# Second attention recomputed with keys on partitions: exponents written where the value products read them, running maxima from a product of their own

### What is the reference?

```python
def _L0_attn_b_ref(x, Wq, Wkv_down, Wk_up, Wv_up, Wo):      # N_HEADS 8, HEAD_DIM 32, KV_LRANK 64
    b, t, _ = x.shape
    q = (x @ Wq.T).reshape(b, t, N_HEADS, HEAD_DIM)
    kv_latent = x @ Wkv_down.T
    k = (kv_latent @ Wk_up.T).reshape(b, t, N_HEADS, HEAD_DIM)
    v = (kv_latent @ Wv_up.T).reshape(b, t, N_HEADS, HEAD_DIM)
    scores = jnp.einsum('bqhd,bkhd->bhqk', q, k) * HEAD_DIM ** (-0.5)
    attn = jax.nn.softmax(scores, axis=-1)
    out = jnp.einsum('bhqk,bkhd->bqhd', attn, v)
    return out.reshape(b, t, N_HEADS * HEAD_DIM) @ Wo.T
...
x = x + _L0_attn_a_ref(_layernorm(x), ...)
x = x + _L0_ffn_ref(_layernorm(x), ...)
x = x + _L0_attn_b_ref(_layernorm(x), ...)
x = x + _L0_ffn_ref(_layernorm(x), ...)
```

### What does the change do?

Everything in `attend_b` is written anew (the old body is the listing above; the new one is below, blank lines left out). The unit stays one head and 512 queries. First TensorE computes each tile's scores with queries on partitions only for the maximum (`rate`), into two PSUM buffers that VectorE reduces. ScalarE scales the four maxima by 1/64 into float16, four products with an identity spread them along the columns (`spread_max`), and ScalarE copies that row block into rows 96 to 127 of q. Rows 96 to 127 of k hold the constant 2, so that the next product of k and q gives the scores with keys on partitions and the maximum already taken off (`scores`, eight blocks of 128 keys by 512 queries, in three single banks). ScalarE's exponent writes each block to SBUF as float32, where the value products of one unit later read it. The row sums come from products with a block of ones, after GpSimd has added the blocks in pairs; ScalarE copies one bank with outputs and sums out, VectorE takes the reciprocal and GpSimd multiplies.

The transposes, the copies of transposed blocks, the float16 parts and the DMA transposes are gone. v stays in SBUF as float32. The loops are unrolled in full.

```diff
+def attend_b(st, q_dram, k_dram, v_all, oT, ident):
-        probs = st.sb(s, "b_probs", [P, TURN_T, SEQ])
-        pT32 = st.sb(s, "b_pT32", [P, FULL_RING, HALF])
-        pTs = st.sb(s, "b_sent_pT", [P, UNITS, 2, n_sent, HALF], F16)
-        turn_ps = [st.ps(s, f"b_turn_ps{i}", [P, HALF]) for i in range(TURN_BANKS)]
-        out_ps = [st.ps(s, f"b_out_ps{i}", [P, HALF]) for i in range(2)]
     nc = st.nc
     heads = NB * HB
+    units = 2 * heads
+    STACK, SLOTS, PAIRS = 3 * HDB, 3, JB // 2
     with ExitStack() as s:
+        probs = st.sb(s, "b_probs", [P, 2, JB, HALF])
+        sums = st.sb(s, "b_sums", [P, 2, PAIRS, HALF])
+        qs = st.sb(s, "b_qs", [P, SLOTS, SEQ], F16)
+        ks = st.sb(s, "b_ks", [P, SLOTS, SEQ], F16)
+        ident16 = st.sb(s, "b_ident16", [P, P], F16)
+        ones = st.sb(s, "b_ones", [P, HDB])
+        negmax = st.sb(s, "b_negmax", [P, 2, TILES])
+        nm16 = st.sb(s, "b_nm16", [P, 2, TILES], F16)
+        kept = st.sb(s, "b_kept", [P, 2, 2, P])
+        inv = st.sb(s, "b_inv", [P, 2, P])
+        max_ps = [st.ps(s, f"b_max_ps{i}", [P, SEQ]) for i in range(2)]
+        score_ps = st.ps(s, "b_score_ps", [P, 3, HALF])
+        out_ps = st.ps(s, "b_out_ps", [P, 2, 2 * P])
+        consts, qk_in = st.sem("b_consts"), [st.sem(f"b_qk_in{i}") for i in range(SLOTS)]
+        rated, max_ready, nm_ready = st.sem("b_rated"), st.sem("b_max_ready"), st.sem("b_nm_ready")
+        spread, shift_ready = st.sem("b_spread"), st.sem("b_shift_ready")
+        scored, exp_done, added, pv_done = st.sem("b_scored"), st.sem("b_exp_done"), st.sem("b_added"), st.sem("b_pv_done")
+        evicted, inv_ready, divided = st.sem("b_evicted"), st.sem("b_inv_ready"), st.sem("b_divided")
         block = s.enter_context(nc.Block())
+        def bank(j):
+            return j % 3 if j < 6 else j - 5
         @block.sync
         def _(sp):
+            for G in range(heads):
+                slot = G % SLOTS
+                if G >= SLOTS:
+                    sp.wait_ge(scored, 2 * JB * (G - SLOTS + 1))
+                for part in range(3):
+                    rows = slice(part * HDB, (part + 1) * HDB)
+                    sp.dma_start(qs[rows, slot, :], q_dram[part // 2, G]).then_inc(qk_in[slot], 16)
+                    sp.dma_start(ks[rows, slot, :], k_dram[part % 2, G]).then_inc(qk_in[slot], 16)
         @block.tensor
         def _(pe):
+            def rate(n):
+                u, t = n // TILES, n % TILES
+                if u >= units:
+                    return
+                slot = u // 2 % SLOTS
+                if t == 0 and u % 2 == 0:
+                    pe.wait_ge(qk_in[slot], 96 * (u // 2 // SLOTS + 1))
+                if n >= 2:
+                    pe.wait_ge(max_ready, n - 1)
+                cols = slice(u % 2 * HALF + t * P, u % 2 * HALF + (t + 1) * P)
                 for c in range(2):
+                    last = pe.matmul(max_ps[n % 2][:, c * CH:(c + 1) * CH], qs[0:STACK, slot, cols],
+                                     ks[0:STACK, slot, c * CH:(c + 1) * CH], start=True, stop=True)
+                last.then_inc(rated, 1)
+            def spread_max(u):
+                if u >= units:
+                    return
+                pe.wait_ge(nm_ready, u + 1)
+                if u:
+                    pe.wait_ge(exp_done, JB * (u - 1) + 4)
+                for t in range(TILES):
+                    last = pe.matmul(score_ps[:, 0, t * P:(t + 1) * P], nm16[:, u % 2, t:t + 1].broadcast_to([P, P]),
+                                     ident16[:], start=t == 0, stop=True, skip_group_check=True)
+                last.then_inc(spread, 1)
+            def scores(u, j):
+                if j == 0:
+                    pe.wait_ge(shift_ready, u + 1)
+                if j >= 6:
+                    pe.wait_ge(exp_done, JB * u + j - 1)
+                elif j >= 3:
+                    pe.wait_ge(exp_done, JB * u + j - 2)
+                elif j >= 1 and u:
+                    pe.wait_ge(exp_done, JB * u + j - 2)
+                slot = u // 2 % SLOTS
+                pe.matmul(score_ps[:, bank(j), :], ks[:, slot, j * P:(j + 1) * P],
+                          qs[:, slot, u % 2 * HALF:(u % 2 + 1) * HALF], start=True, stop=True).then_inc(scored, 1)
+            def times_v(u, half):
+                if u < 0:
+                    return
+                if half == 0 and u:
+                    pe.wait_ge(evicted, u)
+                pe.wait_ge(exp_done, JB * u + 4 * half + 4)
+                for j in range(4 * half, 4 * half + 4):
+                    for t in range(TILES):
+                        pe.matmul(out_ps[t * HDB:(t + 1) * HDB, 0, 0:P], v_all[:, u // 2, j, :],
+                                  probs[:, u % 2, j, t * P:(t + 1) * P], start=j == 0, stop=j == JB - 1,
+                                  skip_group_check=True)
+                pe.wait_ge(added, PAIRS * u + 2 * half + 2)
+                for pair in range(2 * half, 2 * half + 2):
+                    for t in range(TILES):
+                        last = pe.matmul(out_ps[t * HDB:(t + 1) * HDB, 0, P:], ones[:],
+                                         sums[:, u % 2, pair, t * P:(t + 1) * P], start=False,
+                                         stop=pair == PAIRS - 1, skip_group_check=True)
                 last.then_inc(pv_done, 1)
+            pe.wait_ge(consts, 3)
+            for n in range(TILES):
+                rate(n)
+            spread_max(0)
+            rate(TILES)
+            rate(TILES + 1)
+            for u in range(units):
+                rate(TILES * (u + 1) + 2)
+                scores(u, 0)
+                scores(u, 1)
+                times_v(u - 1, 0)
+                rate(TILES * (u + 1) + 3)
+                scores(u, 2)
+                scores(u, 3)
+                rate(TILES * (u + 2))
+                scores(u, 4)
+                scores(u, 5)
+                times_v(u - 1, 1)
+                spread_max(u + 1)
+                rate(TILES * (u + 2) + 1)
+                scores(u, 6)
+                scores(u, 7)
+            times_v(units - 1, 0)
+            times_v(units - 1, 1)
         @block.scalar
         def _(act):
+            def exponentiate(u, j):
+                act.wait_ge(scored, JB * u + j + 1)
+                if u >= 2:
+                    act.wait_ge(pv_done, 2 * (u - 2) + j // 4 + 1)
+                act.activation(probs[:, u % 2, j, :], score_ps[:, bank(j), :], ACT.Exp).then_inc(exp_done, 1)
+            def scale_max(u):
+                if u >= units:
+                    return
+                act.wait_ge(max_ready, TILES * (u + 1))
+                if u >= 2:
+                    act.wait_ge(spread, u - 1)
+                act.activation(nm16[:, u % 2, :], negmax[:, u % 2, :], ACT.Copy, scale=1.0 / SHIFT).then_inc(nm_ready, 1)
+            def keep_shift(u):
+                if u >= units:
+                    return
+                act.wait_ge(spread, u + 1)
+                act.copy(qs[STACK:P, u // 2 % SLOTS, u % 2 * HALF:(u % 2 + 1) * HALF],
+                         score_ps[STACK:P, 0, :]).then_inc(shift_ready, 1)
+            def evict(u):
+                if u < 0:
+                    return
+                act.wait_ge(pv_done, 2 * u + 2)
+                if u >= 2:
+                    act.wait_ge(divided, u - 1)
+                act.copy(kept[:, u % 2, :, :], out_ps[:, 0, :].rearrange("p (k q) -> p k q", k=2)).then_inc(evicted, 1)
+            scale_max(0)
+            keep_shift(0)
+            for u in range(units):
+                for j in range(6):
+                    exponentiate(u, j)
+                scale_max(u + 1)
+                evict(u - 1)
+                keep_shift(u + 1)
+                exponentiate(u, 6)
+                exponentiate(u, 7)
+            evict(units - 1)
         @block.vector
         def _(dve):
+            def row_max(n):
+                u, t = n // TILES, n % TILES
+                if u >= units:
+                    return
+                dve.wait_ge(rated, n + 1)
+                if u >= 2:
+                    dve.wait_ge(nm_ready, u - 1)
+                dve.tensor_reduce(negmax[:, u % 2, t:t + 1], max_ps[n % 2][:], AX.X, ALU.max,
                                   negate=True).then_inc(max_ready, 1)
+            def invert(u):
+                if u < 0:
+                    return
+                dve.wait_ge(evicted, u + 1)
+                if u >= 2:
+                    dve.wait_ge(divided, u - 1)
+                dve.reciprocal(inv[:, u % 2, :], kept[:, u % 2, 1, :]).then_inc(inv_ready, 1)
+            dve.memset(ks[STACK:P, :, :], SHIFT / HDB).then_inc(consts, 1)
+            for n in range(TILES + 2):
+                row_max(n)
+            for u in range(units):
+                row_max(TILES * (u + 1) + 2)
+                row_max(TILES * (u + 1) + 3)
+                row_max(TILES * (u + 2))
+                invert(u - 1)
+                row_max(TILES * (u + 2) + 1)
```

(197 more changed lines are left out.)

148 lines of the change are left out of this document (11 added, 137 removed).

### What does the profiler show before the change?

How to read it: one execution, slowest core, us unless ns; L and a number is a source line. 1 busy time by engine, 2 the same in 40 slices (tenths; PEclk the granted TensorE clock), 3 DMA queues, 4 the chain that set the end, 5 groups by cost and what they waited for, 6 DMA issues and landing times. The chain is left out here.

```text
span 2478.7 us, 62316 instructions
## 1 busy us (share of the span) xinstructions
PE 2199.3 (89%) x22576; PEld 1502.2 (61%) x22576; DVE 2077.6 (84%) x3160; ACT 1822.4 (74%) x2674; POOL 1237.8 (50%) x1482
## 2 busy tenths in 40 slices
PE   5899999999999999999999994556899999999556
PEld 3466676666766676666766664443455555555544
DVE  6899999999999999999999995655799999997473
ACT  1788888888888888888888882115799998998002
POOL 3445444444444544445444452300788888887030
PEclk9999999999999999999999997669799999999866
DMA  2799999999999999999999993006222222222001
GB/s 93 121 196 187 196 187 192 191 192 189 194 189 194 184 197 192 190 189 192 192 189 191 192 194 71 1 8 207 70 69 72 70 69 70 70 69 51 29 1 34
DMA packets 1183691, 333.54 MB, mean 135 GB/s; under 512 B 1145968, under 2 KB 1174512, under 8 KB 1183216
## 3 DMA queue, kind: packets, MB, share of 16 engines
q1 hardware_dynamic: 1182320, 326.97, 74.2%
q10 hardware_dynamic: 1152, 3.62, 0.4%
HBM read 30.57 MB, written 14.68 MB: 18 GB/s over the span
## 5 line engine op out<-in xcount | busy, mean ns | idle before, releaser
L329 PE MATMUL a_out_ps<-a_vs,a_pT 128*128 128x129 f16 x4096 | 726.0, 221 | 48.4 <-ACT a_own_out L378 46.6
L416 DVE SCALAR_TENSOR_TENSOR a_parts<-a_probs,a_parts 128x1024 f16<-128x1024 f32 x512 | 653.2, 1276 | 115.1 <-ACT a_parts L369 115.1
L333 PE MATMUL a_out_ps<-a_vs,a_pT 128*128 128x129 f16 x4096 | 724.5, 219 | 0.0
L331 PE MATMUL a_out_ps<-a_vs,a_pT 128*128 128x128 f16 x4096 | 724.4, 218 | 0.0
L361 ACT ACTIVATE a_probs<-a_score_ps,a_negmax 128x1024 f32<-128x1024 f32 x512 | 571.8, 1117 | 164.9 <-DVE a_negmax L410 164.8
L410 DVE TENSOR_REDUCE a_negmax<-a_score_ps 128x1 f32<-128x1024 f32 x512 | 621.2, 1213 | 2.4 <-PE a_score_ps L315 2.4
L369 ACT ACTIVATE a_parts<-a_probs 128x1024 f16<-128x1024 f32 x512 | 543.5, 1061 | 0.6 <-DMA a_pT<-a_parts 0.6
L329 PEld LDWEIGHTS a_out_ps<-a_vs,a_pT 128*128 128x128 f16 x4096 | 396.4, 97 | 146.1 <-ACT a_own_out L378 99.1
L331 PEld LDWEIGHTS a_out_ps<-a_vs,a_pT 128*128 128x128 f16 x4096 | 402.9, 98 | 44.6
L477 POOL TENSOR_TENSOR acc<-acc,a_own_out 128x256 f32<-128x256 f32 x256 | 247.9, 969 | 352.3 <-DVE a_parts L416 346.4
L311 PE MATMUL a_score_ps<-kh,a_qs 128*128 128x512 f16 x1024 | 388.6, 379 | 10.3 <-DVE a_qs L401 7.0
(11 more groups left out here) (199 smaller groups left out, 2701.4 us busy)
## 6 DMA issues: line engine op xcount, KB each, us to landing
a_pT<-a_parts SPq DMA_TRANSPOSE x512, 5.0
b_qs<-q_parts SPq DMA_DIRECT2D x128, 64.0 KB, 2.0
b_ks<-k_parts SPq DMA_DIRECT2D x128, 64.0 KB, 1.9
q_parts<-b_parts SPq DMA_DIRECT2D x32, 128.0 KB, 1.9
k_parts<-b_parts SPq DMA_DIRECT2D x32, 128.0 KB, 1.9
v_parts<-b_v_all SPq DMA_DIRECT2D x4, 1024.0 KB, 4.6
b_vs<-v_parts SPq DMA_DIRECT2D x32, 128.0 KB, 2.1
b_sent_pT<-b_sent_parts SPq DMA_TRANSPOSE x256, 2.3
```

Of the source, the lines that this page charges most:

```text
L329: pe.matmul(out[:, 0:D + 1], hi, vs[:, G % 2, 0, j, 0:D + 1], start=j == 0, stop=False, skip_group_check=True)
L331: pe.matmul(out[:, 0:D], hi, vs[:, G % 2, 1, j, 0:D], start=False, stop=False, skip_group_check=True)
L333: last = pe.matmul(out[:, 0:D + 1], lo, vs[:, G % 2, 0, j, 0:D + 1], start=False, stop=j == JB - 1, skip_group_check=True)
L416: dve.scalar_tensor_tensor(out=parts[:, T % RING_P, 1, :], in0=probs[:, T % RING_P, :], scalar=PSCALE, in1=parts[:, T % RING_P, 0, :], op0 ...
```

### What were the times without the change?

| | |
|---|---|
| median of 3 runs | 2481.05 us (2480.69 to 2481.33) |
| the profiled execution | 2480.47 us, span 2478.7 us |
| TensorE matmul busy over the span | 2199.3 us (89%) |
| VectorE, ScalarE, GpSimd busy | 2077.6, 1822.4, 1237.8 us |
| window 1780 to 2260 us, all `attend_b`: PE / DVE / ACT / POOL busy | 480.00 / 434.94 / 434.17 / 420.06 us of 480.00 |
| granted TensorE clock in that window | 1.00 |
| window 1700 to 1780 us, the end of `prepare_b` and the start of `attend_b` | PE 55.22 us of 80.00, clock 0.81 |

### What did the forecast say?

The prediction took TensorE to bound the second attention. From 2481 us it took 80 us for 64 units at 7.2 us and 5 us before the first score, and added 5 us for the projection: 2401 us, predicted as 2400, range 2358 to 2448.

### Did it help?

New time over old: 0.9494, so faster.

The changed kernel took 2355.39 us in the median of 4 runs (2354.32 to 2356.8), against 2481.16 us for the kernel before beside it: 0.9494 of the time (95% interval 0.9477 to 0.951), 126 us less. The granted clock is given as a share of 2.4 GHz, so 1.00 is 2.4 GHz and 0.50 is 1.2 GHz.

The account below looks back on a forecast made before the run.

Parts of the forecast that it names:

- TensorE's own sum: A unit of the second attention: score products 1.8 + 1.8, spread 0.35, value and sum products 2.9, together 6.8 us on TensorE.
- The price of a group: Value and sum products in the second attention: 0.43 us for one group alone, 0.22 us for each further one.
- the surcharge for ties: Second attention: TensorE, VectorE and ScalarE held tied by mutual waits, so a unit was put at 7.2 us instead of 6.8.
- the projection: Output projection after the second attention: 31 us in 256 records becomes 512 records over 32 rows, counted as +5 us.
- the first product: Before the second attention's first score: dropping v's low parts and store should save some 5 us.
- The forecast slow case: Tiled products keep 0.43 us a group (+41 us) and the projection doubles (+31 us): about 2550 us; slower given 0.04.

### Why the change gained more than was predicted

**The main cause** is that the change shortens TensorE's program for a unit (one head and 512 queries) from 8.46 to 6.84 us, and that nothing else holds the new unit up. 64 units make 103 of the 126 us. From 1780 to 2100 us of the changed kernel TensorE is busy 320.00 us of 320.00. Taking the row-sum products out of the new unit lowered it to 6.15 us, and the kernel by 40 us. For the old unit TensorE was the bound too: with only a quarter of the transposed columns copied, which took 91 us in 480 off ScalarE, the kernel took 0.9983 of its time.

But shortening TensorE alone gives little. The kernel before with a quarter of its transposes took 2457 us instead of 2480, with a unit of 8.11 us. By the waits in its trace GpSimd (normalising, splitting into parts) and the DMA transposes stop it there: in 460 us GpSimd is busy 413.7, and it is idle 46.3 before the parts it sends, 36.9 of them until a DMA transpose is done and none for another engine. With ScalarE's and VectorE's copies cut as well the kernel still took 2454 us. The change takes the normalising, the parts and the DMA transposes away together with the transposes on TensorE, and so gets past both. No run took the work off GpSimd alone, so this second bound is argued from the waits.

**TensorE's own sum came out right.** The prediction put its new program at 6.8 us: score products at 0.22 us, twelve groups of four value and sum products at 2.9 us in all, a spread of 0.35. Measured were 6.84 us for the unit: 2 x 1.45 us for the value halves, 0.23 us for the spread, 3.7 us for the score products where 3.6 had been put. Two small misses cancel in this, and the 2.9 us were met by luck, as the prediction's own prices (0.43 us for a first group, 0.22 for each further one) add up to 3.1. The price of a group came from three groups in a row at the end of the kernel before (24 records in 0.86 us against 0.43 us for 8 alone); in the middle of the kernel every group stood alone. When the value and sum products were put strip by strip and not with the four strips in turn, 48 records lasted 2.83 us instead of 1.45, and the kernel 2530 us.

The Trainium skill, TensorEngine Tiling (Array Packing), Key Properties, says that tiles work independently, so that their weight loads and products can run side by side. The overlap measured here agrees, by a factor of two for these column strips.

**The first step that failed is the surcharge for ties.** The prediction set the unit at 7.2 us, 0.4 above TensorE's own 6.8, because it held TensorE, VectorE and ScalarE to be tied, and exponent, scaled maximum, spread, copied shift and value half wait for each other. Its own sums, 6.8, 5.9 and 5.9 us, were no tie, and measured were 6.84, 5.5 and 5.2 us a unit (an exponent that follows another costs 0.52 us and not 0.58). The loop of waits exists, but it runs beside TensorE's program instead of being added to it. In the changed kernel the scaled maximum is ready 0.26 us before the spread that needs it. Without the sum products the unit is 6.15 us, and TensorE sits idle 0.20 us before each spread; with the 0.55 us of sum products that lie in the loop it would be some 6.7 us, an estimate that still lies below 6.84. The surcharge cost 0.36 x 64 = 23 of the 45 us by which the forecast was too high.

**The second is the projection.** It was put at +5 us, between a doubling, if strips of 32 rows did not overlap, and a gain, if they did; nothing that had been read decided between the two. In turn, they do overlap. 31.3 us became 17.4 for twice as many records. At clock 0.50 a record cost 0.18 us at full width, 0.04 us with four strips in turn and 0.17 us with one strip at a time, and with the strips one after the other the projection took 88.3 us and the kernel 2428 us (one execution). That swap also changes the order of the places in PSUM that are written, which no run separates from the order of the strips. Against it stands a longer wait for the weights, 9.3 instead of 4.4 us: they now come in eight loads instead of one, and SyncE took 5.21 us to issue these and 0.34 us for the one. Net it is -9 us where +5 was forecast, 14 us of the error.

The Trainium skill, TensorE: Matmul & The Clock Gate, Why this matters for your kernels, says that one product over 32 rows takes as long as one over 128, and gives 3.07 times for four row tiles of 512 columns. The first agrees with 0.17 against 0.18 us; here four strips of 128 columns gave about 4 times at either clock (48 records against 11 in 2 us at 0.50, 80 against 20 at 1.00), and for this shape the measurement decides.

**The rest was left out of the sum**, 9 us. The start and the end of the second attention shrank by 7 us (18.6 to 11.3 us beyond the 64 units) and what follows the projection by 2 us; the first product came 4.5 us earlier, as forecast (5).

**The forecast slow case did not come.** It had tiled products stay at 0.43 us a group and the projection double, for 2550 us. With the strips out of turn its terms come true: a group of value products then cost 0.47 us (8 records of 0.059), and the projection took 88 us. So the risk lay in the order of the products and not in their shape.

### What carries over to other kernels?

Work out the loop of mutual waits as its own sum and take the larger of it and the fullest engine; do not add a surcharge. Before relieving a full engine, add up for every other one its busy time and those of its waits that would stay: here one more bound stood 4% below, and the change that removed both was worth 103 us. Small products should go to different strips in turn, and their price should be read where several groups follow each other.

### What did the hardware show unexpectedly?

With one row strip at a time the granted clock stayed at 0.50 (1.2 GHz) through all 88.3 us of the projection, though TensorE's row was full (30.00 us busy of 30.00). In the kernel before and in the changed one the clock also stood at 0.50 (1.2 GHz) when the projection began, after the idle gap, and in the windows of 2308 to 2310 us and of 2200 to 2202 us it was at 1.00 (2.4 GHz). The products are the same as in the changed kernel and only their order differs. It is one execution, so that the order is what kept the clock down is not shown.

The Trainium skill, TensorE: Matmul & The Clock Gate, Why this matters for your kernels, advises to keep TensorE busy so as to leave the half clock. The full-width projection of before and the four-strip one of the changed kernel agree, and the one-strip projection differs from it, with 0.50 over 88.3 us; the measurement decides for this shape.

A float32 record with 32 columns of weights cost 0.059 us at the full clock with one strip at a time, where full-width records ran at 20 in 2 us, 0.10 us each.
